# One copy of x with the residual folded into the conv weights, row vectors spread by matmul, and padding rows written in the first batch

### What is the reference?

```python
xb = x.reshape(8, 375, 2, 256)                       # x: (8, 750, 256)
h  = einsum('btki,oik->bto', xb, conv_w) + conv_b + xb.mean(axis=2)
h  = layernorm(h) * ln_gamma + ln_beta               # 8 x 375 tokens of 256
h  = h + attention(layernorm(h))                     # 16 heads of 64, causal
z  = layernorm(h)
top1 = argmax(softmax(z @ router_w + router_b))      # 8 experts
for i in range(8):                                   # hidden size 1024
    a, g = split(z @ w1[i] + b1[i])
    y = (a * sigmoid(g)) @ w2[i] + b2[i]
    h = h + where(top1 == i, y, 0)
```

### What was edited?

The host no longer passes x as rows, only its transpose. Half an identity is added to the conv weights on VectorE, so that the conv product holds the residual too; conv_b is added when its result is taken. The vectors conv_b, gamma, beta and router_b come as single rows on ScalarE's queue, are spread over the partitions by two matmuls with a row of ones, and are copied by ScalarE, instead of four partition-broadcast transfers on the sync queue. The low halves of the q weights are made on GpSimd ahead of the first normalisation; those of v go to VectorE, and the low half of the output weights, in eight pieces, waits for the second normalisation. Padding is written once, in the first batch: a block at the start of each region and the seven spare ones. An expert with at least 128 tokens has its last slot end at its last token, so that some of its rows are computed twice; `again` holds, per slot and partition, an out-of-bounds index for the doubled rows, which the index of the output scatter is raised to. ROWS, the slots and the matmuls of a slot stay.

```diff
-        def sum_steps(engine, bb):
-            engine.wait_ge(x_landed, nth(bb, 1, 0) * 16)
-            engine.tensor_tensor(xsum[:, :, :], x_in[:, :, 0:D], x_in[:, :, D:], ALU.add).then_inc(xsum_step, 1)
-            engine.wait_ge(xsum_step, nth(bb, 2, 0))
-            engine.tensor_tensor(xsum[:, :, :], xsum[:, :, :],
-                                 bias2[0:TP, :].unsqueeze(1).to_broadcast([TP, NT, D]), ALU.add)\
-                .then_inc(xsum_step, 1)
...
                     sp.dma_start(wc[:, :, :], conv_w).then_inc(wc_landed, 16)
-                sp.dma_start(x_in[:, :, :], src.rearrange("t p d -> p t d")).then_inc(x_landed, 16)
             load_x(0, True)
...
             wq_rows = w_qkv.rearrange("(c p) n -> c p n", p=128)
             for i in range(3):
                 for c in range(2):
                     cols = slice(i * H * HD, (i + 1) * H * HD)
                     sp.dma_start(wq_raw[:, c, cols], wq_rows[c][:, cols]).then_inc(wq_landed[2 * i + c], 16)
-                    if i == 0 and c == 1:
-                        for dst, src in ((gam, gamma), (bet, beta)):
-                            sp.dma_start(dst[:, :], src.partition_broadcast(128)).then_inc(affine_landed, 16)
-            sp.dma_start(rb[:, :], router_b.partition_broadcast(128)).then_inc(router_landed, 16)
-            sp.dma_start(rw[:, :, :], router_w.rearrange("(c p) e -> p c e", p=128)).then_inc(router_landed, 16)
             sp.dma_start(wo_raw[:, :, :], w_out.rearrange("(c p) n -> p c n", p=128)).then_inc(wo_landed, 16)
...
-            sp.wait_ge(padrow_made, 1)
-            for e in range(E):
-                r = sp.value_load(padrow[0:1, e:e + 1], min_val=e * STRIDE, max_val=e * STRIDE + T)
-                sp.dma_start(rows[bass.ds(r, SLOT), :], pad[:, :]).then_inc(pads_sent, 16)
             ready(0)
             sp.wait_ge(xs_landed[0], 16)
             load_halves(1, (1,))
             load_biases(1)
-            sp.wait_ge(table_made, 1)
-            sp.wait_ge(rows_sent, (B * NT + SPARE) * 16)
+            sp.wait_ge(again_made, 1)
+            sp.wait_ge(rows_sent, B * NT * 16)
...
-            def low_half_v(c):
-                cols = slice(2 * H * HD, 3 * H * HD)
-                pool.wait_ge(w_hi_made, 5 + c)
+            def low_half_q(c):
+                cols = slice(0, H * HD)
+                pool.wait_ge(w_hi_made, 1 + c)
                 pool.tensor_tensor(wq_lo[:, c, cols], wq_raw[:, c, cols], wq_hi[:, c, cols].bitcast(F32),
-                                   ALU.subtract).then_inc(w_lo_v_made, 1)
...
-                if 1 in rels and not first:
-                    pool.wait_ge(conv_taken, nth(b, NT, NT - 1))
-                    sum_steps(pool, b + 1)
+                if first:
+                    low_half_q(0)
+                    low_half_q(1)
...
-                    low_half_v(0)
                 split(b, (7, 8), rels)
...
                     pool.wait_ge(veps_made, nth(b + 1, 2, 1))
                     pool.tensor_tensor(rstd[:, 1, :], veps[:, 1, :], halfs[0:TP, :], ALU.pow).then_inc(rstd_made, 1)
                 if first:
-                    low_half_v(1)
+                    pool.wait_ge(normed, 2)
                     pool.wait_ge(wo_halved, 1)
-                    pool.tensor_tensor(wo_lo[:, :, :], wo_raw[:, :, :], wo_hi[:, :, :].bitcast(F32),
-                                       ALU.subtract).then_inc(wo_halved, 1)
+                    for c in range(NP):
+                        last = pool.tensor_tensor(wo_lo[:, c, :], wo_raw[:, c, :], wo_hi[:, c, :].bitcast(F32),
+                                                  ALU.subtract)
+                    last.then_inc(wo_halved, 1)
...
+                    pool.wait_ge(pads_sent, (E + SPARE) * 16)
                     pool.wait_ge(pos_made, nth(b - 1, 1, 0))
                     stand_alone(pool)
                     for t in range(NT):
                         pool.indirect_dma_start(rows, bass.IndirectOffsetOnAxis(pos[:, t:t + 1], 0),
                                                 rowbuf[:, t, :], None).then_inc(rows_sent, 16)
                 if isinstance(b, int) and b == 0:
                     pool.wait_ge(dve_const, 3)
-                    for s in range(SPARE):
-                        r = E * STRIDE + s * SLOT
-                        pool.dma_start(rows[r:r + SLOT, :], pad[:, :]).then_inc(rows_sent, 16)
+                    for r in [e * STRIDE for e in range(E)] + [E * STRIDE + n * SLOT for n in range(SPARE)]:
+                        pool.dma_start(rows[r:r + SLOT, :], pad[:, :]).then_inc(pads_sent, 16)
...
+            for k, src in enumerate((conv_b, gamma, beta)):
+                ac.dma_start(vec[0:1, k * D:(k + 1) * D], src.unsqueeze(0)).then_inc(vec_landed, 16)
+            ac.dma_start(vec[0:1, 3 * D:], router_b.unsqueeze(0)).then_inc(vec_landed, 16)
+            ac.dma_start(rw[:, :, :], router_w.rearrange("(c p) e -> p c e", p=128)).then_inc(router_landed, 16)
+            ac.wait_ge(vec_spread, 1)
+            copy(bias[:, :], pv[:, 0:D])
+            copy(gam[:, :], pv[:, D:2 * D])
+            copy(bet[:, :], tA[:, 0:D])
...
             ac.wait_ge(slot_rows_made, 1)
-            ac.wait_ge(rows_sent, (B * NT + SPARE) * 16)
-            ac.wait_ge(pads_sent, E * 16)
+            ac.wait_ge(rows_sent, B * NT * 16)
+            for i in range(N_SPLIT):
+                ac.wait_ge(chunk_stored[i], in_place(E, i - N_SPLIT) * 32)
...
             V.memset(rsum[:, :, :], 0.0).then_inc(dve_const, 1)
-            ve.wait_ge(bias_landed, 16)
-            V.tensor_scalar(bias2[:, :], bias2[:, :], 2.0, None, ALU.mult).then_inc(bias_doubled, 1)
+            ve.wait_ge(pool_const, 8)
+            ve.wait_ge(wc_landed, 16)
+            for c in range(4):
+                o = c % 2 * 128
+                last = V.scalar_tensor_tensor(out=wc[:, c, o:o + 128], in0=ident[:, :], scalar=0.5,
+                                              in1=wc[:, c, o:o + 128], op0=ALU.mult, op1=ALU.add)
+            last.then_inc(wc_made, 1)
...
-                    V.scalar_tensor_tensor(out=u[:, index, :], in0=xsum[:, index, :], scalar=0.5,
-                                           in1=src[0:TP, 0:D], op0=ALU.mult, op1=ALU.add).then_inc(conv_taken, 1)
+                    V.tensor_tensor(u[:, index, :], src[0:TP, 0:D], bias[0:TP, :], ALU.add).then_inc(conv_taken, 1)
...
                     if p == 7 and 0 not in rels and 1 in rels:
-                        low_halves(range(3, 4))
-                        ve.wait_ge(router_landed, 32)
+                        low_halves(range(4, 6))
...
-                            low_halves(range(2, 3))
+                            low_halves(range(3, 4))
...
                         if 0 not in rels:
-                            low_halves(range(1))
+                            low_halves(range(2, 3))
...
                         norm_stats(1, b + 1, stats_made, nth(b + 1, 2 * NT, 2 * NT - 1), veps_made)
-                        if 0 not in rels:
-                            low_halves(range(1, 2))
...
-            ve.wait_ge(bias_doubled, 1)
-            sum_steps(ve, 0)
+            ve.wait_ge(vec_made, 1)
             phase_one(ve, emit)
...
-            step(V.tensor_tensor(reached[:, :, :], slotf[:, :].unsqueeze(2).to_broadcast([1, NS, E]),
-                                 ends.unsqueeze(1).to_broadcast([1, NS, E]), ALU.is_ge))
+            settle()
+            step(V.tensor_reduce(ends16[:, 0, :], ends8[:, :, :], AX.X, ALU.add))
+            step(V.scalar_tensor_tensor(out=move16[:, 1, :], in0=full[:, 1, :], scalar=-1.0, in1=full[:, 0, :],
+                                        op0=ALU.mult, op1=ALU.mult))
+            settle()
+            step(V.tensor_scalar(ends16[:, 1, :], ends16[:, 0, :], -1.0, None, ALU.add))
+            step(V.tensor_tensor(move16[:, 0, :], c8(2), move16[:, 1, :], ALU.subtract))
+            settle()
+            step(V.tensor_tensor(reached[:, :, :], slotf[:, :].unsqueeze(2).to_broadcast([128, NS, 2 * E]),
+                                 ends16[:, :, :].rearrange("p a e -> p (a e)").unsqueeze(1)
+                                 .to_broadcast([128, NS, 2 * E]), ALU.is_ge))
             settle()
             step(V.tensor_tensor(jump[:, :, :], reached[:, :, :],
-                                 c8(2).unsqueeze(1).to_broadcast([1, NS, E]), ALU.mult))
-            settle()
-            step(V.tensor_reduce(by_slot(1), jump[:, :, :], AX.X, ALU.add))
-            settle()
-            V.tensor_tensor(table[:, 2, 0:NS], by_slot(1), slot_rows[:, :], ALU.add).then_inc(slot_rows_made, 1)
+                                 move16[:, :, :].rearrange("p a e -> p (a e)").unsqueeze(1)
+                                 .to_broadcast([128, NS, 2 * E]), ALU.mult))
+            settle()
+            step(V.tensor_reduce(row_of[:, :], jump[:, :, :], AX.X, ALU.add))
+            settle()
```

(106 more changed lines are left out.)

20 lines of the change are left out of this document (8 added, 12 removed).

### What does the profiler show before the change?

The page is one execution under the profiler, slowest core; times in us unless marked ns, Lnnn a source line. Parts: engine busy times, 40 slices in busy tenths (PEclk is TensorE's granted clock), DMA queues, the critical chain, the costliest instruction groups (busy, mean ns, idle before and its releaser), DMA issues.

```text
span 1050.8 us, 23657 instructions
## 1 busy us (share of the span) xinstructions
PE 937.9 (89%) x6478; PEld 791.6 (75%) x6479; DVE 736.5 (70%) x2328; ACT 506.2 (48%) x1493; POOL 275.1 (26%) x227
## 2 busy tenths in 40 slices
PE   3289999999999999999999999981799999999996
PEld 2167787878787788778778777771688888888885
DVE  2768768768868878877877877753466666666664
ACT  2165656756655665755765775740222222222221
POOL 1615324153244243332432422211011011101111
PEclk8599999999999999999999999995799999999999
DMA  8234634534533633633623525459764588882110
GB/s 250 92 121 156 215 117 133 173 120 144 184 113 128 208 91 132 211 106 121 207 88 127 174 77 167 139 178 367 274 266 172 191 320 315 300 313 85 45 34 6
DMA packets 77907, 174.88 MB, mean 166 GB/s; under 512 B 11662, under 2 KB 34322, under 8 KB 74768
## 3 DMA queue, kind: packets, MB, share of 16 engines
q1 hardware_dynamic: 61488, 154.81, 42.5%
q0 software_dynamic: 7424, 11.15, 3.5%
q10 hardware_dynamic: 8928, 8.19, 2.6%
HBM read 110.54 MB, written 64.55 MB: 167 GB/s over the span
## 4 chain that ended last, share of the span: by engine, by line
PE 70%; DVE 10%; ACT 9%; issue 6%; DMA 2%; SPq 1%; POOL 0%; DVEq 0%; ACTq 0%; POOLq 0%
PE aux L1107 39%; PE sA L1107 10%; PE pv L1255 6%; ACT probs L637 5%; PE sB L1107 5%; DVE probs L872 2%; PE tA L1107 2%; DVE probs L861 1%; DVE n L818 1%; DMA bias<-in_conv_b 1%; PE sA L1242 1%; PE tA L1323 1%; PE tA L1242 1%; PE tB L1323 1%; ACT probsT L602 1%
## 5 line engine op out<-in xcount | busy, mean ns | idle before, releaser
L637 ACT ACTIVATE probs<-probs,nmax 125x125 f32<-125x125 f32 (+2 forms) x384 | 188.4, 495 | 18.7 <-DVE nmax L861 17.5
L538 POOL TENSOR_TENSOR raw<-raw,raw_hi 128x512 fp32r<-128x512 f32 x96 | 125.5, 1309 | 245.8 <-ACT raw_hi L602 245.6
L872 DVE TENSOR_SCALAR probs<-probs,rinv 125x125 f32<-125x125 f32 (+2 forms) x384 | 156.8, 465 | 4.5
L693 ACT ACTIVATE sg<-gs 128x512 f32<-128x512 f32 x62 | 39.2, 632 | 198.7 <-DVE gs L1064 198.7
L602 ACT ACTIVATE aT_hi<-pv 128x375 fp32r<-128x375 f32 x64 | 31.1, 486 | 185.7 <-PE pv L1255 185.7
L589 POOL DMA_INDIRECT out_rows<-yo,ids x31 | 30.2, 975 | 289.6 <-DVE yo L1082 289.6
L1107 PE MATMUL aux<-nT_hi,wq_hi 128*128 128x376 f32 x256 | 96.3, 376 | 5.5 <-ACT n2T L602 3.7
L1255 PE MATMUL pv<-probsT,vv 125*64 125x375 f32 (+2 forms) x768 | 98.0, 390 | 0.7 <-DVE probsT L877 0.7
L1107 PE MATMUL aux<-ew,actT_hi 128*128 x496 | 95.7, 291 | 0.5 <-DVE ys L1076 0.5
L1255 PEld LDWEIGHTS pv<-probsT,vv 125*64 125x64 f32 x768 | 50.6, 139 | 54.1 <-issue 44.1
L1107 PE MATMUL sA<-kk,qq 64*125 64x375 f32 (+1 forms) x256 | 71.5, 400 | 17.8 <-ACT probsT L602 16.0
(11 more groups left out here) (199 smaller groups left out, 2648.6 us busy)
## 6 DMA issues: line engine op xcount, KB each, us to landing
raw<-in_w SPq DMA_DIRECT2D x96, 256.0 KB, 3.5
expert_w_hi<-raw_hi SPq DMA_DIRECT2D x96, 256.0 KB, 2.0
expert_w_lo<-raw SPq DMA_DIRECT2D x96, 256.0 KB, 2.5
ew<-expert_w_hi SPq DMA_DIRECT2D x8, 3072.0 KB, 12.3
ew<-expert_w_lo SPq DMA_DIRECT2D x8, 3072.0 KB, 10.7
ew<-in_b SPq DMA_DIRECT2D x8, 1024.0 KB, 4.5
xT_in<-in_xT SPq DMA_DIRECT2D x8, 750.0 KB, 5.1
x_in<-in_x SPq DMA_DIRECT2D x8, 750.0 KB
```

Source lines behind the costliest of these rows:

```text
L538: pool.tensor_tensor(raw[:, i, :].bitcast(F32R), raw[:, i, :], raw_hi[:, i, :].bitcast(F32), ALU.subtract).then_inc(chunk_lo_made, 1)
L637: last = nc.scalar.activation(s, s, ACT.Exp, bias=nmax[:, h % 4, t:t + 1], scale=-1.0, accum_out=rsum[:, h % 4, t:t + 1])
L693: nc.scalar.activation(sg[:, j, :], gs[:, j, :], ACT.Sigmoid).then_inc(gated, 1)
L872: last = V.tensor_scalar(s, s, rinv[:, h % 4, t:t + 1], None, ALU.mult)
```

### How fast was the old version?

| what | value |
|---|---|
| time, median of 3 runs | 1051.96 us (1049.67 to 1054.82) |
| the profiled execution: its time, its span | 1052.58 us, 1050.8 us |
| TensorE, VectorE, ScalarE, GpSimd busy | 89%, 70%, 48%, 26% of the span |
| first batch's last x sum on VectorE ends; last conv result taken from | 19.5 us; 23.92 us |
| first transposes of n on TensorE | 45.01 us |
| TensorE busy from 223 to 303 us (about one batch) | 75.9 of 80 us, granted clock 1.00 |
| table of slot rows written (L991) | 723.26 us |
| last of the eight pads landed, by the chain | 731.44 + 6.91 = 738.35 us |
| granted clock from 710 to 743 us, DMA share | 0.52, 0.88 |
| one slot of phase two (775.08 to 784.61) | 9.5 us |

### What was expected?

Three stretches were taken to matter: the start, eight attention batches with the matmul engine busy over nine tenths, and the turn to the experts. The sum was 1052 - 16 - 8 - 1 = 1027 us, range 1019 to 1038.

### What happened to the run time?

Run time went down by 2.7%.

The changed kernel takes 1023.74 us (median of 4 runs, 1023.65 to 1024.78), beside 1053.39 us for the kernel before in 4 runs (1049.67 to 1055.68). The ratio is 0.973, with a 95% interval of 0.9705 to 0.9755. The profiled executions have spans of 1023.0 and 1050.8 us, 27.8 us apart.

The account below looks back on a forecast made before the run.

Parts of the forecast that it names:

- the start: Kernel start up to the first transposes at 45.0 us, a chain where matmuls hardly count: about 16 us less.
- the turn to the experts: Between attention batches and experts: eight pads hold the first token load; written in the first batch, minus 8 to 9 us.
- the batches: Eight attention batches of about 80 us: two GpSimd sums and a 750 KB load disappear, mostly off the path, minus 1.
- GpSimd's subtractions held VectorE's normalisations: In the start: GpSimd's weight-half subtractions, moved before the first normalisation or behind the second, give minus 2 and minus 7.5 us.
- The bias as a short row: In the start: no sum left, bias a short row spread by matmul; last conv result about 17 us, minus 6 to 7.
- The way to a slower time: Short rows late as the broadcast, scatters late as pads, GpSimd pads holding batch one's weight splitting: about 1058 us; slower 0.02.

### Why was the prediction right, and where its reasons were not?

**The time and the direction held.** 1027 us was forecast in a range of 1019 to 1038, and 1023.74 was measured. Of the 27.8 us between the two profiled executions, 24.2 lie in the two stretches that were named: 17.55 in the start, for which 16 were forecast, and 6.65 in the turn to the experts, for which 8 were. The other 3.6 lie in the batches, where 1 was forecast. That the three come near the forecast sum is partly luck, since the errors have both signs and the batches' gain did not come from the work removed there.

**GpSimd's subtractions held VectorE's normalisations: right, and the largest single cause.** Forecast were 2 us less for the three VectorE steps of z, the first normalisation, and 7.5 less for those of n, the second; z went from 3.10 to 1.06 us and n from 8.74 to 1.06. With GpSimd's old order of weight halves put back alone, the kernel took 1034.53 us instead of 1023.74, a VectorE step of 0.41 us lasted 4.58 while GpSimd subtracted for 4.54, and the first transposes came 9.4 us later. This agrees with the Trainium skill, SBUF — State Buffer, Who interferes with whom: a VectorE instruction in a two-port mode, which a tensor_scalar can enter, and a GpSimd instruction exclude each other for a whole instruction instead of sharing. No run here shows the mode. One part of n the prediction put down to the wrong instruction: with the old order back n took 7.25 us and not 8.74, and in the kernel before the last 1.5 us of n go by while GpSimd adds the x rows (42.91 to 44.75 us; n ends at 44.91).

**The bias as a short row: the size was right, the reason wrong.** The prediction put the last conv result at 17 us instead of 23.9, because no sum of the x rows is left and "the bias comes as one short row, spread by a matmul"; it came at 17.04. But with the old partition broadcasts put back the kernel took 1023.37 us, and the broadcast bias landed 6.7 us after its issue, before anything needed it. What had made it late was the load in front of it on the same queue, the second copy of x: with that load put back as well, unread, the bias landed 14.5 us after its issue, the first transposes came at 33.24 us instead of 26.35, and the kernel took 1030.69 us. The step that failed was to take a DMA that lands late for a DMA that is slow, without asking what stands before it.

By the last conv result of four traces the 6.88 us divide so: 5.46 for the load of the copy (21.32 us with it, 15.86 without), 2.60 for the doubled bias and the x sums (23.92 before, 21.32 with them gone, by comparing the two traces and not by a run of their own), less 1.18 for spreading the rows by matmul (17.04 against 15.86). So the gain belongs to the folded residual, which does without the copy and the sums, and the short rows cost a little. The other 10.7 of the start's 17.55 us are the shorter z (2.0) and n (7.7) and a shorter GpSimd step ahead of n (1.76 us before, 0.86 after), which the prediction did not have.

**The turn: the mechanism right, the size 6.65 us instead of 8.** With the eight pads put back at the turn alone the kernel took 1032.57 us, and the token transposes came 6.4 us later. Two terms were mis-sized. The prediction let the last row scatter land at 730 us, 5.6 us after the start of its issue (724.42), and gave 2 us from there to the token transposes; after the change the landing took 6.89 us (703.57 to 710.46) and the way to the transposes 3.3 (to 713.77). The second term could be read before the change: from the landing of the last pad to the transposes it was 3.2 us (738.35 to 741.53). The first could not be read there as it stood. The median of all 24 scatters is 5.9 us in both profiles, but the last one of the kernel before took 12.1 and landed at about 736.5 us, less than 2 us ahead of the last pad. With the pads away it took 6.9, with them put back 11.4. So the pads were slow neighbours as well as the last release, and by these rows a scatter as slow as before would have left less than 2 us of the gain. Nothing returned in the slots, where 1 us was thought possible: from the first token transposes to the end it was 309.3 us before and 309.2 after.

**The batches: 3.6 us instead of 1, and not from the removed work.** With GpSimd's sums and the load of x put back in every batch from the second on, unread, the kernel took 1023.78 us: they were off the path altogether, and even the 1 us forecast for them was too much. In the profile of before, two stretches with a mean granted clock of 0.66 and 0.60 (101 to 105 and 649 to 653 us), a part of each at the lower level of 1.2 GHz, cost 1.64 us each against the same matmuls after; the profile of after has 1.00 there. The runs of the kernel before differ in this among themselves: those with a mean granted clock of 0.963 took 1049.0 to 1049.6 us, those with 0.957 or 0.958 took 1050.2 to 1057.5. Whether the change made such stretches rarer or the profiled executions merely differ in them was not settled.

**The way to a slower time** asked for late short rows, scatters as late as the pads and weight splitting held up by fifteen pads. The short rows' matmul began at 6.58 us, the last scatter landed 6.89 us after the start of its issue, and the fifteen pads took GpSimd 8.31 us from 93.11 us on, with its next split waiting on ScalarE and not on them.

The main cause of the 29.65 us between the medians is that GpSimd's subtractions no longer stand over VectorE's first normalisations: that stretch is 10.7 of the 27.8 us between the two traces, and the time grew by 10.8 when their old order was put back alone. Then come the conv result (6.9, of which the copy of x in front of the bias is 5.5; 7.3 in the time when that load was put back), the pads ahead of the first token load (6.6; 8.8 in the time when they were put back) and the clock (3.3). The times with one part put back hold small differences of the clock as well and do not add up exactly.

### What carries over to other kernels?

When a small load lands late, look at the load before it on its queue, and at how that one is split, before changing how the small one is made. Look at what GpSimd does while VectorE runs one-input steps such as z and n on the path: here subtractions that delayed nothing by their own end cost 9.4 us by VectorE's. After taking away the last release of a wait, read the landing of the next one from the profile, since the gain ends there, and ask whether the one taken away had slowed it.

### What did the runs show of the hardware that was not expected?

A load of 750 KB into 125 partitions of three 2,048-byte rows, in front of the bias, delayed its landing by 7.8 us (14.5 against 6.7 us from issue); the same bytes in 128 partitions of 6,000 bytes delayed it by 1.3 (8.0). The DMA share was shown as full with the slow load in the queue, at 227 to 242 GB/s, and without any, at 389 to 422, so a full share does not tell the rate. The Trainium skill, DMA: Bandwidth & Descriptors, Why a DMA increments its semaphore by 16 and not by 1, states that a load uses the largest number of engines up to 16 that divides the slowest dimension on both of its sides, which for 125 is 5 and for 128 is 16. The landing times agree with it, but the two ways of splitting differ in the length of their rows as well, and no run separated the two or shows how many engines carried a load.
